# Cross attention and an eight-expert feed-forward on one core: centred router weights, transposes of the residual sum, another order in routing

### Which function is being tuned?

```python
def channel_attention(q, k, v):            # 4 heads of 32 channels
    scores = einsum('bhdn,bhen->bhde', qh, kh) * 128 ** -0.5
    return einsum('bhde,bhen->bhdn', softmax(scores), vh)

n = layernorm(x)                            # no scale, no bias, eps 1e-5
att = channel_attention(n*wqg+bqg, c*wkg+bkg, c*wvg+bvg) \
    + channel_attention(n*wql+bql, c*wkl+bkl, c*wvl+bvl)
x1 = x + 2 * att * wp + bp
z = layernorm(x1)
probs = softmax(z @ router_w.T)             # 8 experts, the best 2 are kept
out = x1 + sum over the kept experts e of
      probs[e] * (((gelu(z @ wg[e].T + bg[e])) * (z @ w1[e].T + b1[e])) @ w2[e].T + b2[e])
```

### What was edited?

The router weights are centred once (each expert's weights minus their mean over the features), so that the raw sum x1 can be transposed for the logits. ScalarE copies the sum out of PSUM pair by pair; moments are taken from that copy; attention, transposes and logits are interleaved by pairs of batches. The context copies (c33) move from ScalarE to VectorE, the context's products on ScalarE ahead of the exponentials. In routing the tile's chain comes before three of the four lane comparisons, and INV has one column for each tile, which holds the row's number plus one. The transpose of the second tile's tokens moves into the first tile's products. Counts of fillers change, and a first exponential stands early on ScalarE.

```diff
 # ScalarE
+            sc.activation(act[:, 0, 0, 0:1], ones[:, 0:1], ACT.Exp)
-                sc.copy(c33[:, gs, :, 0:HD], ...).then_inc(c33_done, 1)
+            context_sums(0)
             for g in range(GN):
                 ... # xn
-            for g in range(GN):
-                ... # context sums
-            for g in range(GN):
-                sc.activation(s[:, g], s[:, g], ACT.Exp, scale=SCALE).then_inc(exp_done, 1)
+            context_sums(1)
             for m in range(2):
                 sc.activation(vT[:, m], cT, ...).then_inc(vT_done, 1)
+            for g in range(GN):
+                sc.activation(s[:, g], s[:, g], ACT.Exp, scale=SCALE).then_inc(exp_done, 1)
...
+            first_residual(0)                   # sc.copy(x1 pair, ATT[i])
+            for i in range(1, 4):
+                first_residual(i)
+                transposed_residual(i - 1)      # sc.copy(xcT pair, XCT[i])
+            transposed_residual(3)
...
             transposed(0)
-            transposed(1)
...
+                    if t == 0 and c == 1:
+                        transposed(1)
 # VectorE
+            v.scalar_tensor_tensor(out=rwc[:], in0=RWSUM, scalar=-1.0 / D, in1=rw, op0=ALU.mult, op1=ALU.add)
...
-            both(lambda g: v.tensor_scalar(rsum[:, g], rsum[:, g], col[:, 4:5], 2.0, ALU.mult, ALU.mult))
...
-                        ins = v.bn_stats(stats[...], ATT[g][:, k, j, :])
-                v.tensor_tensor(pairs_of(xc, g), ATT[g], mean..., ALU.subtract).then_inc(xc_done, 1)
+                        ins = v.bn_stats(stats[:, 2 * i + j, :], x1[:, 2 * i + j, :])
...
             lanes(0)
-            lanes(1)
             v.tensor_tensor(in_tile[:], ...)
-            lanes(2)
-            v.tensor_tensor(tile_rhs[:, 0], in_tile[:], src_id...)
-            lanes(3)
+            v.tensor_tensor(tile_rhs[:], in_tile[:], row_id...)
+            for i in range(1, K * B // LG):
+                lanes(i)
             v.wait_ge(inv_ps, 1)
-            v.tensor_copy(src_i[:], INV[:, 0, :]).then_inc(src_done, 1)
+            r = mark(v.tensor_scalar(row_i[:], INV, 1.0, 0.0, ALU.subtract, ALU.max))
+            v.tensor_scalar(src_i[:], row_i[:], 1, None, ALU.logical_shift_right).then_inc(src_done, 1)
...
+            v.wait_ge(gathered[0], 16)
             stage(1, expert_of(v, 1))
 # TensorE
-            warm(15, 6)
+            warm(14, 6)
+            pe.matmul(RWSUM, ones[:], rw, start=True, stop=True).then_inc(rw_ps, 1)
...
                 ctx_sums(g)
+                warm(6 - 4 * g, 6)
                 ... # score products of group g
-            for bank, b0, n in reversed(ATT_BANKS):
-                if bank == 5:
-                    warm(4, 6)
-                    pe.wait_ge(bc_done, 4)
-                pe.matmul(ps[:, bank, 0:n * D], ones[0:1, :], bp[:]...)
-                pe.matmul(ps[:, bank, 0:n * D], ident[:], xs[:, b0:b0 + n, :], ...)
-            warm(8, 6)
+            for i in range(4):
+                if i >= 2:
+                    pe.wait_ge(bc_done, 2 * (i - 1))
+                pe.matmul(ATT[i], ones[:], bp[:]..., start=True, stop=False)   # bp: 128 rows, 127 of zeros
+                pe.matmul(ATT[i], ident[:], xs[:, 2 * i:2 * i + 2, :], start=False, stop=False)
+            warm(4, 6)
             pe.wait_ge(s_done, GN)
-            warm(8, 6)
+            warm(6, 6)
             pe.wait_ge(attn_done, GN)
-            warm(3, 6)
+            warm(4, 6)
...
-            # attention of all batches, warm(3), then by group: transposes, warm, logits
+            attention(0)
+            attention(1)
+            turn(0)
+            attention(2)
+            turn(1)
+            logits(0)
+            attention(3)
+            turn(2)
+            logits(1)
+            turn(3)
+            logits(2)
+            logits(3)
             warm(9, 0)
...
-            warm(14, 5)
+            warm(11, 5)
             ... # INV
-            warm(12, 5)
+            warm(14, 5)
...
+                    if t == 0 and c == 2:
+                        tokens_in(1)
             tokens_in(0)
-            tokens_in(1)
```

More of the change, by code:

```diff
@@ L108, in program @@
         bq_sum = sb("bq_sum", [D, 2])
+        wp2 = sb("wp2", [D, 1])
+        rwc = sb("rwc", [D, E])
         qsum = sb("qsum", [D, 2, B])
@@ L137, in program @@
         digit_i = sb("digit_i", [P, 2, K * B], I32)
-        digit = sb("digit", [P, 2, K * B], F16)
+        tile_of = sb("tile_of", [P, K * B], F16)
+        lane_of = sb("lane_of", [P, K * B], F16)
         start = sb("start", [P, K * B], F16)
@@ L170, in program @@
         G = [ps[:, g, 0:GB * (HD + 1)].rearrange("p (b j) -> p b j", j=HD + 1) for g in range(GN)]
[L171 to L177, removed]
+        CSUM = [ps[:, 2 + g, 0:GB * HD].rearrange("p (b j) -> p b j", j=HD) for g in range(GN)]
+        ATT_BANKS = (4, 5, 2, 3)
+        ATT = [ps[:, n, 0:2 * D].rearrange("p (b d) -> p b d", d=D) for n in ATT_BANKS]
+        XCT = [ps[:, n, 0:2 * D].rearrange("p (b d) -> p b d", d=D) for n in (0, 1, 7, 0)]
+        RWSUM = ps[:, 7, 0:E]
         LOGIT = [ps[:, 6, g * GB * E:(g + 1) * GB * E].rearrange("p (b e) -> p b e", e=E) for g in range(GN)]
         PLACE = ps[:, 4, 0:(B + 1) * E].rearrange("p (b e) -> p b e", e=E)
-        INV = ps[:, 7, 0:2 * T].rearrange("p (c t) -> p c t", t=T)
+        INV = ps[:, 7, 0:T]
         def gate_of(k):
@@ L311, in _ @@
             inverse_root(1)
-            inverse_root(2)
-            inverse_root(3)
+            for g in range(GN):
+                inverse_root(GN + g)
+                pool.wait_ge(mean_done, GN + g + 1)
+                pool.wait_ge(rstd_done, GN + g + 1)
+                gs = slice(g * GB, (g + 1) * GB)
+                pool.tensor_tensor(nmr[:, gs], mean[:, gs], rstd[:, gs], ALU.mult).then_inc(nmr_done, 1)
             def gather(t):
@@ L349, in _, with context_sums @@
             sc.dma_start(small[:], small_pack).then_inc(small_in, 16)
-            sc.dma_start(bp[:], bp_row).then_inc(bp_in, 16)
-            for g in range(GN):
-                gs = slice(g * GB, (g + 1) * GB)
-                sc.wait_ge(c_in[g], 16)
-                sc.copy(c33[:, gs, :, 0:HD], cn[:, gs, :].rearrange("p b (h j) -> p b h j", h=H)).then_inc(c33_done, 1)
-            sc.wait_ge(small_in, 16)
+            sc.wait_ge(bp_zero, 1)
+            sc.dma_start(bp[0:1, :], bp_row).then_inc(bp_in, 16)
+            sc.wait_ge(ones_col, 1)
+            sc.activation(act[:, 0, 0, 0:1], ones[:, 0:1], ACT.Exp)
+            sc.wait_ge(small_in, 16)
+            def context_sums(g):
+                sc.wait_ge(csum_ps, g + 1)
+                for m in range(2):
+                    sc.mul(bc[:, m, g * GB:(g + 1) * GB], CSUM[g], col[:, 2 + m:3 + m]).then_inc(bc_done, 1)
+            context_sums(0)
             for g in range(GN):
@@ L372, in _ @@
                               scale=col[:, 5 + m:6 + m]).then_inc(vT_done, 1)
+            for g in range(GN):
+                sc.wait_ge(s_done, g + 1)
+                sc.activation(s[:, g], s[:, g], ACT.Exp, scale=SCALE).then_inc(exp_done, 1)
             for g in range(GN):
@@ L379, in _, with first_residual, transposed_residual @@
                             sT[hs, g].rearrange("p m b d -> p (m b) d")).then_inc(blk_act, 1)
-            for g in range(GN):
[L381 to L388, removed]
+            def first_residual(i):
+                sc.wait_ge(att_ps, i + 1)
+                sc.copy(x1[:, 2 * i:2 * i + 2, :], ATT[i]).then_inc(x1_done, 1)
+            def transposed_residual(i):
+                sc.wait_ge(xcT_ps, i + 1)
+                sc.copy(xcT[:, 2 * i:2 * i + 2, :], XCT[i]).then_inc(xcT_sb, 1)
+            first_residual(0)
[3 more added lines that the diff above has]
+            transposed_residual(3)
+            for g in range(GN):
+                sc.wait_ge(nmr_done, GN + g + 1)
                 for b in range(g * GB, (g + 1) * GB):
-                    sc.mul(xn2[:, b, :], xc[:, b, :], rstd[:, b:b + 1]).then_inc(xn2_done, 1)
+                    sc.activation(xn2[:, b, :], x1[:, b, :], ACT.Identity, bias=nmr[:, b:b + 1],
+                                  scale=rstd[:, b:b + 1]).then_inc(xn2_done, 1)
             for g in range(GN):
@@ L396, in _ @@
             sc.activation(act[:, 0, 0, 0:1], minus_half[:, 0:1], ACT.Gelu)
[L398 to L401, removed]
             def transposed(t):
@@ L462, in part, with moments @@
                 return a[:, g * GB:(g + 1) * GB]
-            def moments(g):
+            def moments(g, of_mean):
                 st = part(stats, g)
@@ L473, in moments, with variance @@
                 after(k)
-                v.tensor_scalar(part(mean, g), part(mean, g), 0.5, None, ALU.mult).then_inc(mean_done, 1)
-            def variances():
-                both(lambda g: v.scalar_tensor_tensor(out=part(half, g), in0=part(half, g), scalar=0.25,
+                v.tensor_scalar(part(mean, g), part(mean, g), of_mean, None, ALU.mult).then_inc(mean_done, 1)
```

(111 more changed lines are left out.)

37 lines of the change are left out of this document (19 added, 18 removed).

### What did one profiled run look like?

One profiled execution on the slowest core, in us unless ns is written; L12 is line 12 of the kernel. 1 busy time (PEld: TensorE's weight loads), 2 busy tenths in 40 slices (PEclk: granted clock), 3 DMA queues, 4 the chain that ended last, 5 costly groups with the idle time before them and its releaser, 6 DMA issues.

```text
span 131.5 us, 2538 instructions
## 1 busy us (share of the span) xinstructions
PE 105.7 (80%) x826; PEld 85.1 (65%) x826; DVE 90.1 (68%) x291; ACT 57.1 (43%) x162; POOL 62.4 (47%) x73
## 2 busy tenths in 40 slices
PE   6979999996874888989899989798997899970000
PEld 2333549753524788988798879697996899960000
DVE  5758985859673768765887496778873988643091
ACT  1473490396103464524564355444634555610070
POOL 7460000050077815886688548776887322532040
PEclk9999999999999999999999999999999999999655
DMA  2999999203001110111111111111122110001834
GB/s 86 325 418 423 416 422 407 96 11 149 5 20 40 40 42 20 47 40 40 42 40 45 45 35 40 40 46 41 40 40 45 20 40 22 20 22 40 246 113 120
DMA packets 7023, 13.77 MB, mean 105 GB/s; under 512 B 1153, under 2 KB 4354, under 8 KB 7010
## 3 DMA queue, kind: packets, MB, share of 16 engines
q1 hardware_dynamic: 4560, 9.73, 19.7%
q0 software_dynamic: 1472, 3.02, 8.7%
q10 hardware_dynamic: 978, 0.86, 2.1%
HBM read 11.05 MB, written 2.56 MB: 103 GB/s over the span
## 4 chain that ended last, share of the span: by engine, by line
PE 67%; DMA 10%; DVE 7%; ACT 6%; issue 4%; POOL 2%; another core or an unknown queue 1%; SPq 0%; DVEq 0%; ACTq 0%
PE ps L842 17%; PE ps L846 16%; PE ps L854 15%; PE ps L742 6%; ACT act L419 3%; DMA cc<-results_dram 3%; PE ps L789 3%; DMA xg<-tokens_dram,src_i 3%; DMA xs<-x 2%; PE ps L832 2%; PE ps L775 2%; PE ps L776 2%; DMA results_dram<-y,dst_i 2%; PE ps L804 2%; POOL rstd L308 2%
## 5 line engine op out<-in xcount | busy, mean ns | idle before, releaser
L419 ACT ACTIVATE act<-ps,ws 128x128 f32<-128x128 f32 x92 | 31.8, 366 | 31.0 <-PE ps L842 20.1
L707 DVE SCALAR_TENSOR_TENSOR hT<-ps,ws,act 128x128 f32<-128x128 f32 x92 | 30.5, 349 | 18.8 <-PE ps L846 9.9
L842 PE MATMUL ps<-xT,ws 128*128 128x128 f32 x184 | 36.7, 281 | 3.4 <-ACT act L419 2.6
L846 PE MATMUL ps<-xT,ws 128*128 128x128 f32 x184 | 36.9, 282 | 2.3 <-DVE hT L707 2.3
L320 POOL DMA_INDIRECT xg<-tokens_dram,src_i x23 | 28.8, 1251 | 15.4 <-DVE src_i L670 8.7
L325 POOL DMA_INDIRECT results_dram<-y,dst_i x23 | 24.0, 1043 | 23.4 <-DVE y L697 20.0
L842 PEld LDWEIGHTS ps<-xT,ws 128*128 128x128 f32 x184 | 27.9, 191 | 5.0 <-ACT act L419 3.6
L846 PEld LDWEIGHTS ps<-xT,ws 128*128 128x128 f32 x184 | 27.8, 191 | 4.7 <-DVE hT L707 4.7
L854 PE MATMUL ps<-ws,hT 128*128 128x128 f32 x184 | 24.4, 276 | 0.4 <-DVE y L697 0.4
L677 DVE COPY ws<-w_all 128x1672 f32 x23 | 23.7, 1030 | 1.0 <-DVE expert_i L673 0.9
L854 PEld LDWEIGHTS ps<-ws,hT 128*128 128x128 f32 x184 | 22.4, 192 | 0.6 <-DVE y L697 0.6
(11 more groups left out here) (127 smaller groups left out, 83.6 us busy)
## 6 DMA issues: line engine op xcount, KB each, us to landing
w_all<-wpack SPq DMA_DIRECT2D x8, 836.0 KB, 13.5
cc<-ctxn SPq DMA_DIRECT2D x2, 256.0 KB, 4.3
cc<-ctxT SPq DMA_DIRECT2D x1, 512.0 KB, 5.5
tokens_dram<-xn SPq DMA_DIRECT2D x2, 256.0 KB, 2.0
cc<-results_dram SPq DMA_DIRECT2D x2, 256.0 KB, 4.5
cc<-results_dram ACTq DMA_DIRECT2D x2, 256.0 KB, 4.9
out<-xn SPq DMA_DIRECT2D x4, 128.0 KB, 1.8
xg<-tokens_dram,src_i POOLq DMA_INDIRECT x23
```

What stands on the lines that cost most here:

```text
L419: sc.activation(act[:, t % 2, c, :], gate_of(FC * t + c), ACT.Gelu, bias=ws[:, t % SLOTS, 2 * F + c:2 * F + c + 1]).then_inc(act_done, 1)
L707: v.scalar_tensor_tensor(out=hT[:, t % 2, c, :], in0=up_of(FC * t + c), scalar=ws[:, t % SLOTS, 2 * F + FC + c:2 * F + FC + c + 1], in1=ac ...
L842: pe.matmul(gate_of(k), ws[:, w, c * P:(c + 1) * P], xT[:, q, :], start=True, stop=True).then_inc(gate_ps, 1)
L846: pe.matmul(up_of(k), ws[:, w, F + c * P:F + (c + 1) * P], xT[:, q, :], start=True, stop=True).then_inc(up_ps, 1)
```

### How long did it take before?

| what | before |
| --- | --- |
| median of 3 runs | 134.01 us (132.59 to 139.03) |
| profiled execution: time, span | 133.26 us, 131.5 us |
| granted TensorE clock, mean of the span | 0.966 |
| TensorE busy | 105.7 us (80%) |
| VectorE busy | 90.1 us (68%) |
| ScalarE busy | 57.1 us (43%) |
| GpSimd busy | 62.4 us (47%) |
| chain that ended last: TensorE, DMA, VectorE, ScalarE | 67%, 10%, 7%, 6% |

### Did it help?

New time over old: 0.9573, so faster.

| what | before | after |
| --- | --- | --- |
| median of 10 runs each | 135.08 us (132.16 to 139.03) | 127.24 us (126.31 to 129.03) |
| ratio, 95% interval | | 0.9573 (0.9509 to 0.9637) |
| profiled execution: time, span | 133.26 us, 131.5 us | 127.56 us, 125.8 us |
| first product of the tiles | 41.7 us | 37.0 us |
| from there to the end of the last tile product | 76.3 us | 75.4 us |

The kernel became 4.3% faster on this chip; on a second chip the same two kernels gave a ratio of 0.9671 (0.9435 to 0.9908). The ratio is not that of the two medians, because it leaves disturbed executions out, of which the kernel before had many here; 0.9573 of the 134.01 us known before the prediction is 128.3 us. Of the 5.7 us between the two spans, 4.7 lie ahead of the first tile product, 0.9 in the tile loop, 0.1 behind it.

A forecast was written before the change was run, and what follows sets the result against it. The prediction took TensorE to bound the matrix stages, but the change to touch the serial front before the tiles. Savings of 1.1 + 1.15 + 0.7 + 1.2, about 4.1 us, gave 129.9 us, range 127.4 to 132.4.

The forecast's parts named there:

- The attention's start: Start of the attention products, ahead of the expert tiles: forecast at 18.8 us instead of 19.94, about 1.1 us saved.
- From the attention to the logits: Stretch from attention to logits: 7.75 us becomes 6.6 without the mean subtraction, interleaved by pairs of batches; 1.15 us saved.
- Routing: Routing chain ahead of the tile product: two lane comparisons leave, the product's operand halves; about 0.7 us saved.
- The first tile: First expert tile: its products no longer wait for the second gather, as the second tile's transpose moves inside; 1.2 us saved.
- The expert loop: The 23 expert tiles run back to back: nothing in the loop itself changes, so no saving was forecast there.
- The prediction's way to no gain at all: Half-rate fillers ahead of scores delay scores and attention 1.7 us; early token stalls in the loop cost 2.5: 134 us.

### Why was the prediction nearly right?

The main cause of the measured outcome is that the serial front, ahead of the first expert product, became 4.7 us shorter (41.7 to 37.0 us), and that the expert loop behind it runs as long as before, within its own scatter. The prediction named this cause and summed it to 4.1 us; the spans of the two profiled executions differ by 5.7 us, and the ratio is 0.9573 (0.9509 to 0.9637), which makes 128.3 us of the 134.01 us before, inside the forecast 127.4 to 132.4; the median alone, 127.24 us, lies 0.2 us below that range. That the sum came within 0.6 us of the front's 4.7 is in part luck: its terms erred by 0.8 and 0.1 us one way and by 0.2 and 0.1 the other. Term by term:

- **The attention's start: 1.1 us forecast, 1.91 measured.** This is the step that failed, by its size. The prediction gave 5.2 us to the eight preload products (sums put into PSUM ahead of the attention), near the 0.69 and 0.70 us listed for one, so that TensorE's queue ran out at 18.8 us. They took 3.5 us, 0.43 apart, since products over all 128 rows let the next weights load meanwhile. The start was then set by the operands, at 17.87 us, close to the 18 us that the prediction gave for them. With one-row preloads put back alone they took 4.9 us, and the attention still began at 18.02 us. In that run they had begun 0.24 us earlier, so the width explains at most about 0.4 of the 0.9 us by which 18.8 was too late; the rest is 5.2 us for the 4.9 of the one-row products, and small errors in the queue's start and its fillers. Queue and operands had both to move: with the old fillers and one-row preloads put back, the attention began at 20.4 us; with ScalarE's old order alone put back, at 19.1, of which the order is worth about 0.7 us and an input that landed late about 0.6.
- **From the attention to the logits: 1.15 us forecast, 1.24 measured.** The size was right, the credit half wrong. The prediction let the mean subtraction leave the path and then added up TensorE's work, interleaved by pairs of batches. Without the interleaving the stretch up to VectorE's first look at the logits took 6.84 us in place of 6.77 (8.02 before), so the interleaving is worth next to nothing. What held the path was the subtraction of the mean on VectorE: put back without the interleaving, and without the five fillers that stood there before, it made the last transposes begin 6.20 us after the attention in place of 4.63, close to the 5.97 of the kernel before.
- **Routing: 0.7 us forecast, 0.48 measured.** The prediction took two lane comparisons of 0.34 us out of the chain, halved the product of lanes and tiles, and gave back 0.1 for an operation behind it. From the count of places to the start of that product the chain became 0.49 us shorter, not 0.68. The product itself, with one column for each tile in place of two, took 1.36 us in place of 1.57. The two operations behind it gave back 0.22 us, not 0.1.
- **The first tile: 1.2 us forecast, 1.08 measured.** With the second tile's transpose put back ahead of the first tile's products, TensorE waited 1.35 us for the second tile's tokens, and the first product came 0.9 us later than in the kernel after, though its gather had started 0.15 us earlier.
- **The expert loop: nothing forecast, 0.9 us shorter in the pair of traces.** The runs speak for scatter. Run again on another chip, the same kernel had its first product at 37.0 us and a loop of 73.4 us in place of 75.4. On that chip the spans leave an estimated 73.2 to 74.4 us for the loop after, 72.9 and 73.5 before, if the front of the kernel before was 41.7 us there too.

The prediction's way to no gain at all had two parts: eight new fillers ahead of the score products would run at half rate and push the attention back, and the loop would lose time waiting for its next tokens. Neither happened. Six of the fillers took 1.47 us, 0.25 each, at a granted clock of 1.00, and TensorE waited for tokens once in the loop, for 0.33 us.

Why the loop scatters is open. TensorE has a few idle times of 0.5 to 1.05 us in it, at other tiles from trace to trace, and in two or three of them TensorE, VectorE and ScalarE stand still together for 0.2 to 0.5 us; no run here took them apart.

### What carries over to other kernels?

Shortening a serial front is worth its whole length where the loop behind it starts from its last step, provided that the loop takes as long as before. Where two things hold the same step, moving one is worth only the distance to the other: list what must be there for a step, with the time of each, and count filler work among them. Price back-to-back products by the distance from start to start, not by their durations. When many small edits come at once, read the lead at a few fixed places of both traces; it tells the terms apart better than total times that scatter by a microsecond.

### What did the runs show of the hardware?

A product over one row between products over 128 rows costs more than one over 128 rows that are mostly zero. Alternating, eight preloads started 0.63 us apart and took 4.9 us, and the weight load idled 0.33 us ahead of each; with 128 rows in all, they started 0.43 us apart and took 3.5 us, and weights were loaded while the product ahead was still running. The Trainium skill, in "TensorEngine Tiling (Array Packing)", Key Properties, says that a change of tiling mode drains TensorE; if a one-row product is such a change, which no run here shows, the trace agrees, with 0.2 us for each.

TensorE's clock fell where the engine had stood idle for part of a stretch. With the mean subtraction put back, after 1.37 us of work in 3.10 us it was granted at 0.59 and then at 0.50, the 1.2 GHz level; sixteen logit instructions took 2.95 us, against 1.85 at the full 2.4 GHz. The Trainium skill, in "TensorE: Matmul & The Clock Gate", HAM oscillation, tells that gaps between groups of products put the array back to its lower clock; the trace agrees. In the kernel after, with its fillers and no such wait, the granted clock was 1.00 from 17.8 to 37.0 us.

GpSimd's gather issue slowed beside VectorE's weight copies. With the first tile's order put back it took 1.78 us with copies beside it, ending 0.12 us behind the second, and 0.94 for the next ones without. In the kernel after, of 23 gathers, the 17 beside a copy for over 0.5 us took 1.36 to 1.82 us; five that met a copy for at most 0.2 us took 0.94 to 0.97, and the first took 1.17. The Trainium skill, in "SBUF — State Buffer", SBUF: two separate sides, says that such a copy locks GpSimd out of the port through which it writes descriptors; the trace agrees with a slowdown of 0.84 us, though it does not show the port.
